# Products of probabilities with V in two groups a batch instead of four, from rings of eight transposed probabilities

### Which function is being tuned?

```python
# first attention: 16 heads of 16
q = _split_heads(Q @ Wq.T + bq)
k = _split_heads(K @ Wk.T + bk)
v = _split_heads(V @ Wv.T + bv)
scores = jnp.einsum('bhqd,bhkd->bhqk', q, k) * scale
attn = jax.nn.softmax(scores, axis=-1)
ctx = jnp.einsum('bhqk,bhkd->bhqd', attn, v)
...
# second attention: 8 heads of 64
scores = jnp.einsum('bhnd,bhmd->bhnm', q, k) * scale
attn = jax.nn.softmax(scores, axis=-1)
out = jnp.einsum('bhnm,bhmd->bhnd', attn, v)
...
x = x + _L0_xattn_ref(_layernorm(x, axis=-1), ctx_1024, ctx_1024, ...)
x = x + _L0_ffn_ref(_layernorm(x, axis=-1), ...)
x = x + _L1_xattn_ref(_layernorm(x, axis=-1), ctx_1024, ...)
x = x + _L1_ffn_ref(_layernorm(x, axis=-1), ...)
```

### What does the change do?

Each attention calls `weighted` in two places a batch instead of four, twice in a row in each. In the first attention the groups 2 and 3 of the batch before run at step 1, and the groups 0 and 1 of the batch at hand at step 5. In the second it is the last two pairs of heads of the batch before at step 3, and the first two of the batch at hand at step 7. The rings of transposed probabilities have eight buffers instead of four. The calls stay behind the scores of their step in the first attention, and behind the transpose in the second.

```diff
@@ attention0_block
+        RING = 8
-        prob_t = [m.sb(f"prob_t{j}", [P, GW]) for j in four]
+        prob_t = [m.sb(f"prob_t{j}", [P, GW]) for j in range(RING)]
-        PV_STEPS = {2: 0, 4: 1, 6: 2}
+        PV_STEPS = {1: (-1, (2, 3)), 5: (0, (0, 1))}
@@ probs(b, s)
-                if n >= 4:
-                    act.wait_ge(pv_done, (n - 4) // 2 + 1)
-                nc.scalar.activation(prob_t[n % 4][:, :], ps_g[n % 2][:, G_AT:G_AT + GW], ACT.Exp).then_inc(p_ready, 1)
+                if n >= RING:
+                    act.wait_ge(pv_done, (n - RING) // 2 + 1)
+                nc.scalar.activation(prob_t[n % RING][:, :], ps_g[n % 2][:, G_AT:G_AT + GW], ACT.Exp).then_inc(p_ready, 1)
@@ weighted(b, g)
-                                               prob_t[(2 * g + j // 2) % 4][0:rows, at:at + S],
+                                               prob_t[(b * PAIRS + 2 * g + j // 2) % RING][0:rows, at:at + S],
@@ TensorE's order of work
-                    if s == 1 and exists(b - 1):
-                        weighted(b - 1, 3)
-                    if s in PV_STEPS and exists(b):
-                        weighted(b, PV_STEPS[s])
+                    if s in PV_STEPS:
+                        back, groups = PV_STEPS[s]
+                        if exists(b + back):
+                            for g in groups:
+                                weighted(b + back, g)
@@ attention1_block
-    T_LAG, PV_LAG = 3, 5
+    T_LAG, RING = 3, 8
+    PV_STEPS = {3: (-1, (4, 6)), 7: (0, (0, 2))}
-        prob_t = [m.sb(f"prob_t{j}", [P, KC * S]) for j in range(4)]
+        prob_t = [m.sb(f"prob_t{j}", [P, KC * S]) for j in range(RING)]
@@ copy_transposed(n)
-                if n >= 4:
-                    dve.wait_ge(pv_done, (n - 4) // 2 + 1)
-                nc.vector.tensor_copy(prob_t[n % 4][:, :], ps_p[n % 2][:, 0:KC * S]).then_inc(t_ready, 1)
+                if n >= RING:
+                    dve.wait_ge(pv_done, (n - RING) // 2 + 1)
+                nc.vector.tensor_copy(prob_t[n % RING][:, :], ps_p[n % 2][:, 0:KC * S]).then_inc(t_ready, 1)
@@ weighted(n)
-                                               prob_t[(n + j) % 4][0:rows, kc * S:(kc + 1) * S],
+                                               prob_t[(n + j) % RING][0:rows, kc * S:(kc + 1) * S],
@@ TensorE's order of work
-                    if h % 2 == 1 and head_exists(n - PV_LAG):
-                        weighted(n - PV_LAG)
+                    if h in PV_STEPS:
+                        back, heads = PV_STEPS[h]
+                        if exists(b + back):
+                            for first in heads:
+                                weighted((b + back) * H + first)
```

### Where does the old version spend its time?

One profiled execution on the slowest core, in us unless ns is written; L12 is line 12 of the kernel. 1 busy time (PEld: TensorE's weight loads), 2 busy tenths in 40 slices (PEclk: granted clock), 3 DMA queues, 4 the chain that ended last, 5 costly groups with the idle time before them and its releaser, 6 DMA issues. The chain is left out here.

```text
span 2589.3 us, 52426 instructions
## 1 busy us (share of the span) xinstructions
PE 2352.2 (91%) x18157; PEld 2093.0 (81%) x18157; DVE 1653.3 (64%) x3945; ACT 1166.9 (45%) x2326; POOL 1200.3 (46%) x1175
## 2 busy tenths in 40 slices
PE   4699999997179995999999999859999999999999
PEld 2488888886179994888888888749999999999998
DVE  5477777776458864777777766555555555555555
ACT  2355555554157763555555555423333333333332
POOL 4344444443510005778778776523333343334343
PEclk9799999997589997999999999779999999999999
DMA  4555445542257643233333322000000000000001
GB/s 132 139 116 116 113 113 116 120 107 85 90 184 246 221 163 109 72 79 78 78 76 78 79 73 62 17 25 13 18 12 18 12 18 12 18 12 14 17 12 51
DMA packets 140218, 201.83 MB, mean 78 GB/s; under 512 B 43850, under 2 KB 121362, under 8 KB 134418
## 3 DMA queue, kind: packets, MB, share of 16 engines
q1 hardware_dynamic: 120530, 163.72, 23.2%
q0 software_dynamic: 19520, 35.91, 5.0%
HBM read 106.49 MB, written 23.59 MB: 50 GB/s over the span
## 5 line engine op out<-in xcount | busy, mean ns | idle before, releaser
L1968 POOL TENSOR_TENSOR e_hid_s<-e_hid,e_hid_s 128x512 fp32r<-128x512 f32 (+1 forms) x231 | 271.3, 1175 | 536.9 <-ACT e_hid_s L2028 536.9
L1997 DVE TENSOR_TENSOR e_hid<-e_sg,e_ps_u 128x512 f32<-128x512 f32 (+1 forms) x231 | 145.6, 630 | 384.8 <-ACT e_sg L2021 320.7
L872 POOL TENSOR_SCALAR a_prob<-a_prob,a_row_inv 100x361 f32<-100x361 f32 x256 | 307.1, 1201 | 138.7 <-DVE a_row_inv L920 131.3
L61 PE MATMUL e_ps_g<-all_x_s,e_w_s 128*128 128x512 f32 (+1 forms) x1386 | 325.5, 370 | 31.0 <-POOL e_w_s L1960 31.0
L1981 DVE SCALAR_TENSOR_TENSOR all_acc<-e_ps_d,e_wt,all_acc 128x256 f32<-128x256 f32 x825 | 343.1, 476 | 1.2 <-PE e_ps_d L61 1.2
L61 PEld LDWEIGHTS e_ps_d<-e_w_s,e_hid_s 128*128 128x128 f32 x2475 | 325.3, 190 | 12.2 <-POOL e_hid_s L1968 2.1
L61 PE MATMUL e_ps_d<-e_w_s,e_hid_s 128*128 128x256 f32 x2475 | 332.5, 282 | 1.4 <-POOL e_hid_s L1968 1.4
L61 PE MATMUL e_ps_u<-all_x_s,e_w_s 128*128 128x512 f32 (+1 forms) x1386 | 319.9, 366 | 0.0
L352 DVE TENSOR_REDUCE a_neg_max<-a_ps_e 100x1 f32<-100x361 f32 x512 | 248.1, 525 | 68.4 <-PE a_ps_e L565 67.5
L2028 ACT CAST e_hid_s<-e_hid 128x512 fp32r<-128x512 f32 (+1 forms) x231 | 132.9, 575 | 338.2 <-DVE e_hid L1997 224.3
L61 PEld LDWEIGHTS e_ps_g<-all_x_s,e_w_s 128*128 128x128 f32 x1386 | 241.0, 190 | 54.4 <-POOL e_w_s L1960 31.1
(11 more groups left out here) (216 smaller groups left out, 4299.9 us busy)
## 6 DMA issues: line engine op xcount, KB each, us to landing
w_w<-in_w SPq DMA_DIRECT2D x40, 1024.0 KB, 6.6
a_ks<-a_kl SPq DMA_DIRECT2D x256, 90.5 KB
a_ks<-a_kt_s SPq DMA_DIRECT2D x256, 90.2 KB, 3.1
e_w<-in_we SPq DMA_DIRECT2D x33, 384.0 KB, 3.0
a_ctx<-in_ctx POOLq DMA_DIRECT2D x32, 361.0 KB, 3.5
a_ks<-a_kt_s POOLq DMA_DIRECT2D x128, 90.2 KB, 2.8
a_ctx<-in_ctx SPq DMA_DIRECT2D x32, 361.0 KB, 3.5
a_qs<-q_parts SPq DMA_DIRECT2D x96, 100.0 KB, 4.2
```

The costliest lines, as they stand in the source:

```text
L61: ins = nc.tensor.matmul(out, x, y, start=first and n == 0, stop=last and n == len(parts) - 1)
L872: nc.gpsimd.tensor_scalar(prob[n % 6][:, 0:NK], prob[n % 6][:, 0:NK], row_inv[:, b % 2, h:h + 1], None, ALU.mult).then_inc(n_ready, 1)
L1968: nc.gpsimd.tensor_tensor(hid_s[q][1][:, 0:cols], hid[q][:, 0:cols], hid_s[q][0][:, 0:cols].bitcast(F32), ALU.subtract).then_inc(hid_low, 1)
L1997: nc.vector.tensor_tensor(hid[q][:, 0:cols], sg[q][:, 0:cols], ps_u[q][:, 0:cols], ALU.mult).then_inc(hid_ready, 1)
```

### What were the times without the change?

| what | value |
|---|---|
| time before, median of 3 | 2594.37 us (2592.94 to 2599.17) |
| profiled execution: its time, its span | 2591.4 us, 2589.3 us |
| busy over the span: TensorE, its weight loads, VectorE, ScalarE, GpSimd | 2352.2, 2093.0, 1653.3, 1166.9, 1200.3 us |
| 500 to 522 us (first attention): TensorE, VectorE, ScalarE, GpSimd busy | 21.45, 17.05, 11.68, 11.92 of 22.00 us, granted clock 1.00 |
| 1200 to 1560 us (second attention): the same | 356.73, 255.33, 202.73, 281.72 of 360.00 us, granted clock 1.00 |
| TensorE's waits in 1200 to 1560 us | on GpSimd's scaling of probabilities, 3.3 us in 9 waits |

### What did the forecast say?

TensorE was taken to bound both attentions, with fewer switches between full-width products and column bands saving time: 2594 - 16 (second attention) - 4 (first) = 2574 us, 8 times in 10 between 2557 and 2590 us.

### Faster or slower?

Run time went up by 0.56%.

The kernel with the change takes 2610.21 us (median of 4 runs, 2608.07 to 2611.73), the kernel before 2593.88 us (median of 4, 2592.94 to 2599.17). The ratio is 1.0056, with a 95% interval of 1.0042 to 1.0071: 16 us slower. The profiled execution has a span of 2607.4 us, against 2589.3 us.

The account below looks back on a forecast made before the run.

Parts of the forecast that it names:

- a gain of 16 us in the second attention: Second attention: 18.6 us saved by running a second group right behind the first, less about 3 us of waits on GpSimd's scaling.
- TensorE bounds both attentions.: Both attentions: TensorE sets the time; in the second it is busy for 356.73 of 360 us.
- The cost of a switch between full-width products and column bands: Second attention, around `weighted`: 0.16 us to enter and 0.13 us to leave, so 0.29 us saved twice a batch.
- some waits: Second attention, steps that become shorter: a few waits on GpSimd's scaling may take back 3 us of the 18.6 us.
- about 0.4 us of the removed 0.66 us to return there as a wait: First attention, step 2 losing its group: TensorE waits again, as `project_v` in step 3 awaits VectorE's divide; 13 us at most.
- a saving of 11 to 14 us: First attention: a second group behind the first adds about 0.49 instead of 0.66 us, saving 0.17 us or more twice a batch.
- VectorE's divide before `project_v`: First attention, step 3: `project_v` already waits for this divide, so about 0.4 us was expected to return as a wait.
- The other side: Both attentions: uneven steps cost more than switches, 8 us lost in the first, 26 against 18.6 in the second; slower: 0.06.

### Why was the prediction wrong?

The prediction was 2574 us, from a gain of 16 us in the second attention and of 4 us in the first. It came to 2610 us.

The main cause: the first attention became 31.3 us longer, because groups 0 and 1 left steps 2 and 4 for step 5. At steps 2 and 4 a single group had filled time in which TensorE had to wait for other engines anyway; at step 5 the two are added in full. With the calls of the first attention put back in their old places, and all else as changed, the kernel took 2581.59 us. With only groups 0 and 1 put back, and groups 2 and 3 still together at step 1, it took 2579.9 us, so groups 0 and 1 account for all of the loss. The ring of eight and a pair as such are excluded by these two runs, and ScalarE's copy behind the pair by one in which ScalarE copied later (2613.96 us).

Point by point:

- "TensorE bounds both attentions." This held for the busy share, 21.45 of 22 us in the first attention, but the share does not tell whether a piece of work lies in the way of the end. At step 2, TensorE was busy through just the time that the bank `ps_x` needed to be read by ScalarE and VectorE: from the start of K's projection to the next use of the bank, the unstacking, it was 2.47 us before, with the group in between, and 2.44 us after, without it. The Trainium skill, Perfetto Trace Analysis, Optimizing Tensor Performance, advises that independent matmul groups rotate through different PSUM banks, so that the evacuation of one overlaps the next. In line with it, the first attention, which has one such bank, now waits 18.4 us at the unstacking, while the second, which has two, waits 4.0 us with its projections for VectorE's reading of their bank (1.5 us before). No run here changed the number of banks.
- The cost of a switch between full-width products and column bands was read rightly. In the second attention a second group right behind the first was to save 0.29 us, 18.6 us in all, 16 us after some waits; its scores went from 626.1 to 611.7 us, 14.4 us less. In the first, a pair holds TensorE for 504.45 - 503.28 = 1.17 us, where the single group took 0.66 us: the second adds 0.51 us, and the prediction had 0.49 us. The Trainium skill, TensorEngine Tiling (Array Packing), Key Properties, states that a change of tiling mode drains TensorE; the fixed cost read from the trace of the second attention before, 0.16 us to enter and 0.13 us to leave, is in line with it.
- The step that failed: "about 0.4 us of the removed 0.66 us to return there as a wait", at step 2 alone. With groups 2 and 3 moved behind the second projection of K, and ScalarE's copy later (which gained nothing alone), step 2 was freed of its group and of its wait, and was 0.71 us shorter than before the change. Three steps lost a group, so they should have given 3 x 0.71 = 2.13 us, against 0.52 + 1.30 = 1.82 us added at steps 1 and 5: a gain of 0.31 us a batch. They gave 0.01, 0.29 and 0.42 us. So 0.70 us returned at step 2, 0.42 at step 4 and 0.29 at step 6, 1.41 us in all against a forecast 0.4 us. The term was mis-sized at the step that was looked at, and missing at the two others.
- The sum did not follow from its own terms either: a saving of 11 to 14 us, less a return of 0.4 x 32 = 13 us, leaves -2 to 1 us for the first attention, not 4 us. Against a loss of 31.3 us this is the smaller error.
- Step 2 was mis-sized because the wrong chain was read. The prediction took VectorE's divide before `project_v` as the next thing that ends late, and that wait is unchanged (6.4 us in 30 waits over the whole stage, before and after). The one that came forward lies before it: the unstacking needs the bank that holds K's projection until VectorE has taken its lower part, and it cost nothing before only because the group covered it.
- At the end of step 4 stands the transpose of the maxima, which needs VectorE's split of them into two parts. Its wait of 0.30 us carries the name "issue", since the profile shows no releaser, but it ends right behind that split (the first two lines below). Step 6 now waits 0.28 us for a maximum between its two products, as VectorE is still taking the maxima of steps 5 and 6 in one row (the last two). The first attention's timeline of the kernel after has both:

```profile
511.59 0.17 DVE L364 TENSOR_TENSOR a_m<-a_neg_max,a_m 100x8 fp32r<-100x8 f32 x1
...
511.83 0.09 PEld L543 LDWEIGHTS a_ps_g<-all_ident,a_m 100*16 100x16 f32 x1 [0.48 <-issue]
...
514.00 2.01 DVE L353 TENSOR_REDUCE a_neg_max<-a_ps_e 100x1 f32<-100x361 f32 x4 [1.35 <-PE a_ps_e L566]
...
515.02 0.16 PEld L566 LDWEIGHTS a_ps_e<-a_ks,a_qs 96*100 96x100 f32 x1 [0.28 <-DVE a_neg_max L353]
```

- The other side was told as uneven steps that cost more than the switches: the whole 0.66 us back at step 2, 8 us lost in the first attention, and waits of 0.4 us twice a batch on GpSimd's scaling in the second, about 2609 us in all. That it lies so near to 2610 us is luck. Step 2 did return in full, but the first attention lost 31.3 us, and the second gained 14.4 us: its waits on GpSimd went only from 9.0 to 9.5 us.

What stays open: no run put back group 0 or group 1 alone, and none filled both gaps behind the projections of K, so the shares of steps 2 and 4 are read from traces. With groups 2 and 3 behind the second projection of K, step 4 lost its return too (1.48 us, 0.71 us less than before the change), while step 6 kept its own (1.91 us). The kernel then took 2595.95 us, no longer slower than before the change (2595.15 us).

### What carries over to other kernels?

Before work is moved off an engine that seems full, find for the place that it leaves what the next instruction there waits for, and when that would be ready without it: a group that stands between the use of a bank and its next use may be a free filler, though the engine is 98% busy, as TensorE was here. The number that decides is not the idle time that the profile shows now, but the distance from the producer's start to the consumer's start, less the work that stays between them. Where fewer switches are wanted, gather the work from places that are truly bound by the engine, and leave in each gap as much as it holds: with groups 0 and 1 left as fillers at steps 2 and 4, the pair of groups 2 and 3 at step 1 cost nothing (the first attention took 491.8 us, against 491.3 us before the change).

### What did the runs show of the hardware?

A cast on VectorE of 8 elements in each of 100 partitions (`m2`, the upper part of the maxima) took 0.17 us at step 7 and 1.57 us at step 3. At step 3 GpSimd subtracts the context's upper part at the same time, and the cast ends with it, in the kernel after (the first lines) and in the run with groups 2 and 3 behind the second projection of K (the second lines), where the two overlap for a shorter time:

```profile
509.75 1.77 POOL L256 TENSOR_TENSOR a_ctx_s<-a_ctx,a_ctx_s 128x724 fp32r<-128x724 f32 x1
...
509.99 1.57 DVE L362 CAST a_m<-a_neg_max 100x8 fp32r<-100x8 f32 x1
...
517.67 0.17 DVE L362 CAST a_m<-a_neg_max 100x8 fp32r<-100x8 f32 x1
```

```profile
515.63 1.76 POOL L256 TENSOR_TENSOR a_ctx_s<-a_ctx,a_ctx_s 128x724 fp32r<-128x724 f32 x1
...
516.30 1.13 DVE L362 CAST a_m<-a_neg_max 100x8 fp32r<-100x8 f32 x1
```

509.75 + 1.77 = 511.52 and 509.99 + 1.57 = 511.56 us; 515.63 + 1.76 = 517.39 and 516.30 + 1.13 = 517.43 us. In these two kernels, and in the kernel before, all 28 long casts of the first attention end 0.03 to 0.05 us behind the subtraction. The cast stands in the chain that ends step 4, so in the kernel after a subtraction on GpSimd sets when TensorE may go on there. In the second run the subtraction starts 0.67 us ahead of the cast instead of 0.24 us; the cast is 0.44 us shorter, and step 4 is 0.42 us shorter. This fits what the Trainium skill, SBUF — State Buffer, Terms, says of a port pair that VectorE and GpSimd share and that is locked for a whole instruction; no run here moved the subtraction alone, so for this kernel it is read from the traces and not tested.
